# First network: from the sums of the attention loop to the mixed rows in one block, by chunks of four node tiles

## What was changed

`project_back` replaces the blocks from the load of the small rows up to the mixing by one. The weights `Wa` and the three small rows are asked for when it begins, the weights first. Division, transposes, ACT's copies, the sigmoid, its product, the transposes back and the mixing each go by seven chunks (six of four node tiles, one of one). All copies out of PSUM before the products are ACT's. DVE makes the shares between the masks of types 2 and 3, and scales X by one minus the share after the mask of type 4; the mixing is then one operation per node tile that reads the transposed product straight from PSUM. `layer_norm` is as before. The diff, without the removed helpers `untranspose_all` and `typed_linear`, which are shown above:

```diff
@@ -1586,50 +1520,141 @@
             prepare(nc, k, f"{n}_p", X, [W["Wk"][l], W["Wv"][l], W["Wq"][l]], W["Watt"][l], W["Wmsg"][l], W["pri"][l],
                     table, q3, acc)
             attend_rows(nc, k, f"{n}_e", order, order.row, table, 2 * D, "dot", (D, 2 * D), heads, q3, acc)
-        with ExitStack() as ctx:
-            agg = sb("agg", [P, NT, D], F32, ctx)
-            a_t = sb("a_t", [P, NP], F32, ctx)
-            o_t = sb("o_t", [P, NP], F32, ctx)
-            den = sb("den", [P, NT * heads], F32, ctx)
-            al = sb("al", [P, NT], F32, ctx)
-            sk = sb("sk", [P, rels], F32, ctx)
-            gain = sb("gain", [P, 2, D], F32, ctx)
-            load_rows(nc, k, f"{n}_ld", [(sk[:, :], row_bcast(W["skip"][l])), (gain[:, 0, :], row_bcast(W["ln_g"][l])),
-                                         (gain[:, 1, :], row_bcast(W["ln_b"][l]))])
-
-            def normalise(link, dve):
-                hw = D // heads
-                a3 = acc[:, :].rearrange("p (t c) -> p t c", c=hw + 1)
-                link(dve.tensor_scalar(den[:, :].unsqueeze(2), a3[:, :, hw:hw + 1], 1e-16, None, ALU.add))
-                link(dve.reciprocal(den[:, :], den[:, :]))
-                link(dve.tensor_tensor(flat(agg[:, :, :]).rearrange("p (t c) -> p t c", c=hw), a3[:, :, 0:hw],
-                                       over_last(den[:, :], hw), ALU.mult))
-            steps(nc, f"{n}_norm", normalise)
-            transpose_all(nc, k, f"{n}_at", agg, a_t)
-            typed_linear(nc, k, f"{n}_o", a_t, W["Wa"][l], o_t, silu=True)
-            untranspose_all(nc, k, f"{n}_on", o_t, agg)
-            s_sk = ctx.enter_context(signal(nc, f"{n}_s_sk"))
-            s_mix = ctx.enter_context(signal(nc, f"{n}_s_mix"))
-            hit = sb("hit", [P, NT], F32, ctx)
-            with nc.Block() as block:
-                @block.scalar
-                def _(act):
-                    act.activation(sk[:, :], sk[:, :], ACT.Sigmoid).then_inc(s_sk, 1)
-
-                @block.vector
-                def _(dve):
-                    link = Chain(dve, s_mix).link
+        gain = sb("gain", [P, 2, D], F32)
+        project_back(nc, k, n, X, acc, W["Wa"][l], W["skip"][l], W["ln_g"][l], W["ln_b"][l], gain, heads)
+        layer_norm(nc, k, f"{n}_ln", X, gain[:, 0, :], gain[:, 1, :])
+
+
+def project_back(nc, k, n, X, acc, w_d, skip_d, gain_d, shift_d, gain, heads):
+
+
+    s = k.s
+    NT, NP = s.NT, s.NP
+    types = w_d.shape[0]
+    hw = D // heads
+    parts = chunked(NT, 4)
+    with ExitStack() as ctx:
+        def sb(nm, shape, dt=F32):
+            return ctx.enter_context(nc.sbuf_tensor(f"{n}_{nm}", shape, dt))
+
+        def sem(nm):
+            return ctx.enter_context(signal(nc, f"{n}_{nm}"))
+
+        w = sb("w", [P, types, D])
+        agg = sb("agg", [P, NT, D])
+        a_t = sb("a_t", [P, NP])
+        o_t = sb("o_t", [P, NP])
+        xm = sb("xm", [P, 2, NP])
+        den = sb("den", [P, NT * heads])
+        al = sb("al", [P, NT])
+        rest = sb("rest", [P, NT])
+        hit = sb("hit", [P, NT])
+        sk = sb("sk", [P, types])
+        s_w, s_skip, s_gain, s_sk, s_agg, s_tr, s_at, s_xm, s_mm, s_full, s_sig, s_o, s_un, s_d = (sem(x) for x in (
+            "s_w", "s_skip", "s_gain", "s_sk", "s_agg", "s_tr", "s_at", "s_xm", "s_mm", "s_full", "s_sig", "s_o", "s_un",
+            "s_d"))
+        a3 = acc[:, :].rearrange("p (t c) -> p t c", c=hw + 1)
+
+        def bank(c):
+            a, m = parts[c]
+            return k.psum[:, c, 0:m * P]
+
+        def columns(x, c):
+            a, m = parts[c]
+            return x[:, a * P:(a + m) * P]
+
+        with nc.Block() as block:
+            @block.sync
+            def _(sp):
+                sp.dma_start(w[:, :, :], w_d.rearrange("t i o -> i t o")).then_inc(s_w, 16)
+                sp.dma_start(sk[:, :], row_bcast(skip_d)).then_inc(s_skip, 16)
+                sp.dma_start(gain[:, 0, :], row_bcast(gain_d)).then_inc(s_gain, 16)
+                sp.dma_start(gain[:, 1, :], row_bcast(shift_d)).then_inc(s_gain, 16)
+                sp.wait_ge(s_gain, 32)
+
+            @block.vector
+            def _(dve):
+                ch = Chain(dve, s_d)
+
+                def pick(t):
+                    if t >= 2:
+                        dve.wait_ge(s_mm, t - 1)
+                    dve.scalar_tensor_tensor(xm[:, t % 2, :], k.type_row[:, :], float(t), a_t[:, :],
+                                             ALU.is_equal, ALU.mult).then_inc(s_xm, 1)
+
+                def shares():
                     dve.wait_ge(s_sk, 1)
-                    link(dve.memset(al[:, :], 0.0))
-                    for t in range(rels):
-                        link(dve.tensor_scalar(hit[:, :], k.type_col[:, :], float(t), sk[:, t:t + 1],
-                                               ALU.is_equal, ALU.mult))
-                        link(dve.tensor_tensor(al[:, :], al[:, :], hit[:, :], ALU.add))
-
-                    link(dve.tensor_tensor(agg[:, :, :], agg[:, :, :], X[:, :, :], ALU.subtract))
-                    link(dve.tensor_tensor(agg[:, :, :], agg[:, :, :], over_last(al[:, :], D), ALU.mult))
-                    link(dve.tensor_tensor(X[:, :, :], X[:, :, :], agg[:, :, :], ALU.add))
-            layer_norm(nc, k, f"{n}_ln", X, gain[:, 0, :], gain[:, 1, :])
+                    ch.link(dve.memset(al[:, :], 0.0))
+                    for t in range(types):
+                        ch.link(dve.tensor_scalar(hit[:, :], k.type_col[:, :], float(t), sk[:, t:t + 1],
+                                                  ALU.is_equal, ALU.mult))
+                        ch.link(dve.tensor_tensor(al[:, :], al[:, :], hit[:, :], ALU.add))
+                    ch.link(dve.tensor_scalar(rest[:, :], al[:, :], -1.0, 1.0, ALU.mult, ALU.add))
+
+                def bend(c):
+                    dve.wait_ge(s_sig, c + 1)
+                    dve.tensor_tensor(columns(o_t, c), columns(xm[:, types % 2, :], c), bank(c), ALU.mult).then_inc(s_o, 1)
+
+                def mix(c):
+                    a, m = parts[c]
+                    dve.wait_ge(s_un, c + 1)
+                    for j in range(m):
+                        ch.mark(dve.scalar_tensor_tensor(X[:, a + j, :], k.psum[:, c, j * P:(j + 1) * P],
+                                                         al[:, a + j:a + j + 1], X[:, a + j, :], ALU.mult, ALU.add))
+
+                ch.link(dve.tensor_scalar(den[:, :].unsqueeze(2), a3[:, :, hw:hw + 1], 1e-16, None, ALU.add))
+                ch.link(dve.reciprocal(den[:, :], den[:, :]))
+                for a, m in parts:
+                    dve.tensor_tensor(flat(agg[:, a:a + m, :]).rearrange("p (t c) -> p t c", c=hw),
+                                      a3[:, a * heads:(a + m) * heads, 0:hw],
+                                      over_last(den[:, a * heads:(a + m) * heads], hw), ALU.mult).then_inc(s_agg, 1)
+                dve.wait_ge(s_at, len(parts))
+                for t in range(types):
+                    pick(t)
+                    if t == 2:
+                        shares()
+                    if t == 4:
+                        ch.link(dve.tensor_tensor(X[:, :, :], X[:, :, :], over_last(rest[:, :], D), ALU.mult))
+                for c in range(len(parts)):
+                    bend(c)
+                    if c >= 1:
+                        mix(c - 1)
+                mix(len(parts) - 1)
+
+            @block.tensor
+            def _(pe):
+                for c, (a, m) in enumerate(parts):
+                    pe.wait_ge(s_agg, c + 1)
+                    for j in range(m):
+                        last = pe.transpose(k.psum[:, c, j * P:(j + 1) * P], agg[:, a + j, :], k.ident[:, :])
+                    last.then_inc(s_tr, 1)
+                pe.wait_ge(s_w, 16)
+                for t in range(types):
+                    pe.wait_ge(s_xm, t + 1)
+                    for c in range(len(parts)):
+                        last = pe.matmul(bank(c), w[:, t, :], columns(xm[:, t % 2, :], c),
+                                         start=t == 0, stop=t == types - 1)
+                        if t == types - 1:
+                            last.then_inc(s_full, 1)
+                    if t < types - 1:
+                        last.then_inc(s_mm, 1)
+                for c, (a, m) in enumerate(parts):
+                    pe.wait_ge(s_o, c + 1)
+                    for j in range(m):
+                        last = pe.transpose(k.psum[:, c, j * P:(j + 1) * P], o_t[:, (a + j) * P:(a + j + 1) * P],
+                                            k.ident[:, :])
+                    last.then_inc(s_un, 1)
+
+            @block.scalar
+            def _(act):
+                act.wait_ge(s_skip, 16)
+                act.activation(sk[:, :], sk[:, :], ACT.Sigmoid).then_inc(s_sk, 1)
+                for c in range(len(parts)):
+                    act.wait_ge(s_tr, c + 1)
+                    act.activation(columns(a_t, c), bank(c), ACT.Copy).then_inc(s_at, 1)
```

(53 more changed lines are left out.)

## The program it belongs to

```python
def typed_linear(x, types, W):
    out = jnp.zeros((x.shape[0], W.shape[-1]), x.dtype)
    for t in range(W.shape[0]):
        out = out + jnp.where((types == t)[:, None], x @ W[t], 0.0)
    return out

def gt_layer(x, src, dst, ntype, etype, Wk, Wq, Wv, Wa, pri, Watt, Wmsg, skip, g, b):
    ...
    den = jax.ops.segment_sum(ex, dst, num_segments=n)
    alpha = ex / (den[dst] + 1e-16)
    m = rel_apply(v_j, etype, Wmsg)
    agg = jax.ops.segment_sum(alpha[..., None] * m, dst, num_segments=n)
    out = jax.nn.silu(typed_linear(agg.reshape(n, HID), ntype, Wa))
    al = jax.nn.sigmoid(skip[ntype])[:, None]
    out = out * al + x * (1.0 - al)
    mu = out.mean(-1, keepdims=True)
    var = ((out - mu) ** 2).mean(-1, keepdims=True)
    return (out - mu) / jnp.sqrt(var + EPS) * g + b
```

## The kernel as it stood

| what | us |
|---|---|
| measured, median of 3 | 5327.35 |
| the profiled execution's own time | 5333.61 |
| its span | 5331.9 |
| PE busy | 3841.2 (72%) |
| DVE busy | 3417.0 (64%) |
| ACT busy | 1427.5 (27%) |
| POOL busy | 1410.2 (26%) |
| mean granted clock of TensorE, share of full | 0.792 |
| second layer: last sum of the loop starts | 3108.20 |
| second layer: division by the denominators, 3200 columns | 3.49 |
| second layer: shares `al`, 17 operations, 3188.38 to 3192.45 | 4.07 |
| second layer: three passes over 3200 columns that mix | 3.49 each |

### Profiler output for the unedited kernel

How to read it: one execution, slowest core, us unless ns; L and a number is a source line. 1 busy time by engine, 2 the same in 40 slices (tenths; PEclk the granted TensorE clock), 3 DMA queues, 4 the chain that set the end, 5 groups by cost and what they waited for, 6 DMA issues and landing times. The chain is left out here.

```text
span 5331.9 us, 80609 instructions
## 1 busy us (share of the span) xinstructions
PE 3841.2 (72%) x20241; PEld 2389.8 (45%) x20242; DVE 3417.0 (64%) x6908; ACT 1427.5 (27%) x3278; POOL 1410.2 (26%) x1385
## 2 busy tenths in 40 slices
PE   2678888887795767679576665849999567773576
PEld 0335443333344656434465633434444345542465
DVE  8987777766555777574577766760110466667798
ACT  2530000111022333112233312320110245552355
POOL 0430000000007777000777700000000177771000
PEclk7985699998896666789667677979999767676777
DMA  0000201122146666104666605956556255552441
GB/s 5 0 0 0 112 32 69 81 102 102 54 189 185 181 184 176 18 13 198 181 183 182 173 15 169 324 186 234 191 198 246 72 167 166 165 165 51 149 121 52
DMA packets 339213, 678.59 MB, mean 127 GB/s; under 512 B 49532, under 2 KB 239997, under 8 KB 316541
## 3 DMA queue, kind: packets, MB, share of 16 engines
q1 hardware_dynamic: 275421, 498.68, 27.8%
q0 software_dynamic: 63648, 178.14, 12.1%
HBM read 509.90 MB, written 166.75 MB: 127 GB/s over the span
## 5 line engine op out<-in xcount | busy, mean ns | idle before, releaser
L1041 POOL DMA_INDIRECT g_e_got<-relation_table,g_e_idx x832 | 809.3, 973 | 723.6 <-issue 687.6
L1041 POOL DMA_INDIRECT ga_e_got<-gat_table,ga_e_idx x416 | 454.7, 1093 | 1297.2 <-ACT ga_e_idx L961 1170.7
L1727 PE MATMUL psum<-adj_hot_s,adj_hot_d 128*128 128x512 bf16 (+1 forms) x2912 | 613.6, 371 | 110.2 <-issue 89.5
L1141 PE MATMUL psum<-g_e_wtd,g_e_hot 128*128 128x136 f32 x1664 | 549.9, 433 | 93.3 <-DVE g_e_wtd L1299 92.1
L1727 PEld LDWEIGHTS psum<-adj_hot_s,adj_hot_d 128*128 128x128 bf16 x2912 | 271.6, 101 | 452.9 <-issue 144.1
L1141 PE MATMUL psum<-ga_e_wtd,ga_e_hot 128*128 128x260 f32 x832 | 381.7, 587 | 115.8 <-DVE ga_e_wtd L1299 115.5
L1703 DVE TENSOR_SCALAR adj_hot_s<-adj_wide,adj_node 128x3200 bf16<-128x3200 f16 x416 | 435.4, 1047 | 0.2 <-issue 0.2
L1141 PEld LDWEIGHTS psum<-g_e_wtd,g_e_hot 128*128 128x128 f32 x1664 | 378.5, 283 | 117.5 <-DVE g_acc L1312 52.3
L1093 PE MATMUL psum<-g_q,g_e_hot_q 128*128 x2496 | 382.1, 279 | 62.9 <-DVE g_e_prod L1180 43.5
L1982 PE MATMUL psum<-ggn_adj_buf,ggn_M 128*128 128x512 f32 (+1 forms) x1050 | 403.7, 547 | 2.5 <-PEq L645 2.5
L1093 PEld LDWEIGHTS psum<-g_q,g_e_hot_q 128*128 128x128 bf16 x2496 | 290.8, 129 | 120.3 <-issue 68.6
(11 more groups left out here) (496 smaller groups left out, 6858.9 us busy)
## 6 DMA issues: line engine op xcount, KB each, us to landing
ggn_adj_buf<-adjacency_t SPq DMA_DIRECT2D x75, 1600.0 KB, 7.0
relation_table<-g_p_out SPq DMA_DIRECT2D x50, 1024.0 KB, 3.8
adjacency<-adj_cum SPq DMA_DIRECT2D x25, 1600.0 KB, 5.2
gd_ring<-adjacency_t SPq DMA_DIRECT2D x125, 320.0 KB, 3.0
g_e_hot_q<-by_dst_gather SPq DMA_DIRECT2D x208, 128.0 KB, 3.0
g_e_hot<-by_dst_scatter SPq DMA_DIRECT2D x52, 512.0 KB, 4.3
g_e_hot_p<-by_dst_gather SPq DMA_DIRECT2D x208, 128.0 KB
nb_cum<-adjacency SPq DMA_DIRECT2D x25, 1024.0 KB, 12.6
```

The lines of the kernel that those rows point to most:

```text
L1041: pool.indirect_dma_start(got[:, q, u, :], None, table[:, :], bass.IndirectOffsetOnAxis(ap=idx[:, q, u:u + 1], axis=0)).then_inc(s_got[q], 16)
L1141: pe.matmul(k.psum[:, SUM_BANK + u, 0:FW], hot[:, b, q * GRP + u, :], wtd[:, q, u, :], start=True, stop=True).then_inc(s_sum[u], 1)
L1727: last = pe.matmul(k.psum[:, b, 0:n], hot_d[:, h, u, :], hot_s[:, u % RING, at:at + n], start=False, stop=False, skip_group_check=True)
```

## A guess before measuring

It took the stage, run twice, as one chain through DVE, PE and ACT that bounds the kernel there. Savings of 4 + 2.5 - 0.7 + 16.3 = 22 us per layer, 44 in all, gave 5283 us, range 5272 to 5297.

## Timing with the edit

Run time went down by 0.66%.

| | before | after |
|---|---|---|
| measured, median | 5327.26 us (4 runs, 5325.46 to 5328.91) | 5290.68 us (4 runs, 5290.51 to 5297.89) |
| the profiled execution's span | 5331.9 us | 5296.1 us |
| mean granted clock of TensorE | 0.792 | 0.794 |
| stage of layer 1, start of the last sum to start of the norm | 95.2 us | 68.6 us |
| stage of layer 2, the same | 95.7 us | 70.0 us |

The ratio of the two is 0.9934, 95% interval 0.9922 to 0.9947: 36.6 us less. But the two stages alone gave 26.7 + 25.7 us, in exact times 52.3 us. Some 16 us were lost again in code that the change does not touch. First the stage of the second layer after, beside the earlier trace rows: the timeline of DVE.

The account below looks back on a forecast made before the run.

Parts of the forecast that it names:

- the main term: Tail of each layer's stage, last product to norm: 28.1 us before, 11.8 forecast, 16.3 us saved.
- the stage is one chain: Each layer's stage, run twice: one chain through DVE, PE and ACT, with POOL idle.
- all taken out of it comes off the kernel: Both layers' stages: every microsecond removed there is a microsecond of the kernel, 44 us in all.
- the tail's saving: Last product to norm: chunked sigmoid and products overlap the last matmuls, 28.1 us becomes 11.8, saving 16.3 per layer.
- The pace of the 25 mixing operations: Mixing in the tail: 25 operations of 128 columns at some 0.26 us, 6.5 us.
- the block's end: End of the block, after the mixing and before the norm: 0.9 us of the 11.8 us tail.
- the removed block of small loads: Last sum to division: DVE's 5.25 us falls to about 1.2 for one block begin, 4 us saved.
- Division to first mask: Division to first product mask: 12.2 us falls to roughly 8.5, net 2.5 saved after the possible skip-load delay.
- ACT waiting for the skip row: Before the first mask: ACT's copies wait for the skip load behind 512 KB of weights, giving back up to 2 us.
- the 17 small operations that make the shares: Among the eight products: about 4 us of DVE work overruns the 1.88 us slack once, costing 0.7 us.
- The sum per layer: Each layer's stage: 4 + 2.5 - 0.7 + 16.3 = 22 us saved, 44 in all.
- The stated way to the other side: Long stages behind: lower TensorE clock makes 3841 us of PE one to two per cent longer, total about 5335 us.

## Review

### Why the prediction was right, and where its sum was not

The prediction was 5283 us, with a range of 5272 to 5297, and faster; the kernel took 5290.7 us. The direction, the main term and the range were right; that the number came within 8 us is partly luck, as two errors of opposite sign met in it. The main cause of the gain is the tail of each layer's stage, from the last product to the norm: with the old whole-width tail put back inside the new block the kernel took 5323.7 us, 33.0 us more than the changed kernel, and that stretch took 27 us again instead of 10.

- It said that the stage is one chain and that all taken out of it comes off the kernel. The first half is true: the two stages went from 95.2 and 95.7 us to 68.6 and 70.0 us. The second half is the step that failed. Of 52.3 us saved there, 36.6 reached the total.
- It sized the tail's saving at 16.3 us per layer; it measured 17.7 and 18.2. The pace of the 25 mixing operations (0.26 us) was right. The mixing began 0.5 us after the products and not 1.3, the mixing with the sigmoid's products between took 9.2 us and not 9.6, and the block's end cost 0.3 us and not 0.9.
- It put the removed block of small loads at 4 us, with 1.2 us left for the start of the new block; the saving was 5.3 and 4.9, since only 0.33 us of idle time is left before the division.
- Division to first mask was put at 8.5 us, with up to 2 more for ACT waiting for the skip row. It took 8.8 us. ACT did wait, 4.21 us in the second layer, but then copied the chunks that lay ready without a gap and was done 0.6 us after PE's last transpose, as in the first layer, where it began its copies 0.84 us sooner. The wait cost nothing that shows.
- It let the 17 small operations that make the shares, placed between two masks, stall the products by 0.7 us; PE waited 0.58 us once in each layer.
- The sum per layer came to 22 us and the traces show 26. This error of 8 us in all was hidden by a larger one of 16 us on the other side, the saving lost in a later loop, which the prediction had not thought of.
- The stated way to the other side, a lower clock of TensorE behind the stage, did not come: the mean granted clock was 0.792 before and 0.794 after.

Where the 16 us went: into the edge loop of the fourth network, 1000 us behind the second layer's stage, whose code is the same. There POOL issues 416 gathers back to back and sets the pace. An issue that begins during DVE's multiply of 128x1024 (1.22 us) is held, ends about 0.8 us after that multiply and lasts up to 1.99 us instead of 0.95. The held time was 61.1 us in 72 issues before and 77.0 us in 91 issues after, and the loop grew from 580.2 to 596.0 us. That this is the cause and not a bystander was shown by cutting the multiply in two: no issue lasted over 1.48 us, the loop took 568.9 us in the old kernel and 569.9 us in the changed one, and the two totals then differed by 53.1 us, near the 52.3 us of the stages.

The Trainium skill, page "SBUF — State Buffer", section "Who interferes with whom", says that a DVE instruction with two SBUF inputs contends with a GpSimd instruction that reads SBUF, and that the one which comes second waits for all of the other. The traces agree for an issue that comes second: the multiply reads two SBUF operands, a gather takes its row numbers from SBUF, and the issue ends about 0.8 us after the multiply. They agree on the second input too: beside DVE's addition with one input in SBUF and one in PSUM none of 119 issues was held (0.94 to 0.95 us), where multiplies with as much left to run gave 1.02 to 1.21 us. They do not show the other direction: 38 multiplies before and 24 after began while an issue was running, and they took 1.22 to 1.26 us against 1.22 to 1.23 for the others. No run changed the multiply's inputs alone, so the port itself was not shown.

Why the loop meets the multiply more often after the change is only partly settled. The multiplies follow the gathers, so the two lock into a pattern that repeats every two rounds: about 45.35 us in the old kernel, between 45.3 and 47.7 us, mostly near 46.6, in the slower ones. Little divides them: an issue that began together with the multiply was not held (0.946 us), and one that began 0.058 us later took 1.988 us. The pattern does not hang on the changed block: a pause of about 4 us ahead of the loop threw the old kernel from the first (580.2 us) into the second (592.6 us) and cost 13.9 us in all. But the changed kernel was found in the slower one with no pause, with one memset and with four (596.0, 593.6, 592.7 us), and with its old tail put back (593.1 us); each kernel has one trace. What picks the pattern, the time of the loop's entry or the placement of the code, stays open. The two differences ahead of the loop that the traces also show, some 2.6 us more before the first network and about 3.6 us less in the second, cancel nearly; both are there in the pair with the halved multiply as well, and they were not pursued.

### What to carry to other kernels

A whole-width chain of sigmoid, product, transpose, copy and three passes at the end of a stage is a good place to look for chunks. Here it took 28 us and by chunks 10, of which 9.2 us are DVE's own mixing and products. Small loads and coefficient work belong beside the products, where the engine that makes them idles; a slack of 1.88 us per round takes 4 us of them at the price of one stall of 0.6 us. And when a local saving is added to the total, compare the starts of all later stages in the two traces: here a loop that POOL paces gave back 16 of 52 us by falling into another alignment with DVE.

### What the runs showed of the hardware

- POOL's issue of an indirect gather is held by a DVE multiply with two SBUF inputs that began ahead of it and still runs 0.14 us after the issue's start; it then ends about 0.8 us after the multiply. Issues of 0.95 us became up to 1.99 us with a multiply of 1.22 us, and at most 1.48 us with two halves. A DVE addition with one input in PSUM held none of 119 issues (0.94 to 0.95 us). In the first network's loops, whose multiply is 128x512 (0.68 us), none lasted over 1.47 us.
- Two operations of half the width cost DVE more (twice 0.69 us against 1.22) and the kernel less: in the changed kernel 5267.9 us against 5290.7, in the old one 5321.0 against 5328.3.
- A pause of about 4 us ahead of a loop in which two engines lock to each other moved the total by 13.9 us (interval 8.5 to 20.3), some 10 us more than the pause.
